# V weights by key head between the x tiles in the first stage of an attention and gate kernel

## The edit

V's weights are laid out by key head, so that each of the four transfers holds one head's weights for all input features; they are issued between the x tiles. A plan lists which (tile, head, number of heads) products follow the turning of each tile: tiles 0 to 2 are multiplied head by head, tile 3 partly, tiles 4 to 15 with all four heads at once. Each tile is turned directly before its own products. x comes in two half rows with a semaphore each; the reduced weights are issued after x tile 6 instead of 4; ScalarE runs one square root ahead of the first tile.

```diff
+FIRST_PLAN = [
+    (0, [(0, 0, 1)]),
+    (1, [(1, 0, 1), (0, 1, 1), (1, 1, 1)]),
+    (2, [(2, 0, 1), (2, 1, 1), (0, 2, 1), (1, 2, 1), (2, 2, 1)]),
+    (3, [(0, 3, 1), (1, 3, 1), (2, 3, 1), (3, 0, 4)]),
+] + [(t, [(t, 0, 4)]) for t in range(4, NT)]
+VPART = [p for _, ps in FIRST_PLAN for p in ps]
...
+        VADD_AT.setdefault(min(_t + 1, NT - 1), []).append(_i + _k)
...
+            x_load(0)
             e.dma_start(out=c_id[:], in_=i128).then_inc(s_id, 16)
-            e.dma_start(out=xs[1], in_=xb[128:256, :]).then_inc(s_x[1], 16)
-            for i in range(4):
-                e.dma_start(out=wv3[:, 8 * i:8 * i + 8, :].rearrange("p fc c -> p (fc c)"),
-                            in_=wvp[:, 4096 * i:4096 * (i + 1)]).then_inc(s_wv[i], 16)
+            wv_load(0)
+            x_load(1)
+            wv_load(1)
             for t in range(2, NT):
                 e.wait_ge(s_tr, 4 * (t - 1))
-                e.dma_start(out=xs[t % 2], in_=xb[128 * t:128 * t + 128, :]).then_inc(s_x[t % 2], 16)
-                if t == 4:
+                x_load(t)
+                if t < 4:
+                    wv_load(t)
+                if t == 6:
                     e.dma_start(out=law3.rearrange("p fc c -> p (fc c)"), in_=law).then_inc(s_law, 16)
...
                 for i in range(8):
+                    if i % 4 == 0:
+                        e.wait_ge(s_x[t % 2][i // 4], 16 * (t // 2 + 1))
                     e.bn_stats(bst[:, 6 * i:6 * i + 6], x[:, 512 * i:512 * i + 512])
...
-                if t >= 2:
-                    vadd(t - 2)
-            vadd(NT - 2)
-            vadd(NT - 1)
+                for i in VADD_AT.get(t, ()):
+                    vadd(i)
...
+            e.activation(c_scr[:], c_eps[:], AF.Sqrt, bias=c_eps[:], scale=1.0)
...
+            def value(i):
+                t, k, n = VPART[i]
                 e.wait_ge(s_tev, 4 * t + 4)
+                e.wait_ge(s_wv[k + n - 1], 16)
+                if i >= 2:
+                    e.wait_ge(s_vadd, i - 1)
                 for fc in range(32):
+                    mm = e.matmul(bank[4 + i % 2][:, 0:128 * n], tile_of(t)[:, fc, :], wv4[:, k:k + n, fc, :],
+                                  start=fc == 0, stop=fc == 31)
                 mm.then_inc(s_v, 1)
...
-            turn(0)
-            for t in range(NT):
-                if t + 1 < NT:
-                    turn(t + 1)
-                value(t)
+            for t, parts in FIRST:
+                if t is not None:
+                    turn(t)
+                for i in parts:
+                    value(i)
```

More of the change, by code:

```diff
@@ L106, in av_steps @@
     return [n - 3] if i >= 3 else []
+FIRST_PLAN = [
[4 rows of a table added]
+] + [(t, [(t, 0, 4)]) for t in range(4, NT)]
+VPART = [p for _, ps in FIRST_PLAN for p in ps]
+FIRST = []
+VADD_AT = {}
+_i = 0
+for _t, _ps in FIRST_PLAN:
+    FIRST.append((_t, list(range(_i, _i + len(_ps)))))
+    for _k in range(len(_ps)):
+        VADD_AT.setdefault(min(_t + 1, NT - 1), []).append(_i + _k)
+    _i += len(_ps)
 def build_nc():
@@ L138, in build_nc @@
         c_eps = SB("c_eps", [128, 1], F32)
+        c_scr = SB("c_scr", [128, 1], F32)
         kmx = SB("kmx", [128, 4], F32)
@@ L170, in build_nc @@
         kt = [b16(55808, 2048), b16(59904, 2048)]
-        wv3 = b16(0, 16384).rearrange("p (fc c) -> p fc c", c=512)
+        wv4 = b16(0, 16384).rearrange("p (k fc c) -> p k fc c", k=4, c=128)
         xs = [b16(32768, 4096), b16(40960, 4096)]
@@ L187, in build_nc @@
         s_cst, s_id, s_law, s_cs = sem("s_cst"), sem("s_id"), sem("s_law"), sem("s_cs")
-        s_x = [sem("s_x0"), sem("s_x1")]
+        s_x = [[sem(f"s_x{i}{j}") for j in range(2)] for i in range(2)]
         s_wv = [sem(f"s_wv{i}") for i in range(4)]
@@ L210, in _, with x_load, wv_load @@
         def _(e):
-            e.dma_start(out=xs[0], in_=xb[0:128, :]).then_inc(s_x[0], 16)
+            def x_load(t):
+                for j in range(2):
+                    e.dma_start(out=xs[t % 2][:, 2048 * j:2048 * j + 2048],
+                                in_=xb[128 * t:128 * t + 128, 2048 * j:2048 * j + 2048]).then_inc(s_x[t % 2][j], 16)
+            def wv_load(k):
+                e.dma_start(out=wv4[:, k, :, :].rearrange("p fc c -> p (fc c)"),
+                            in_=wvp[:, 4096 * k:4096 * k + 4096]).then_inc(s_wv[k], 16)
+            x_load(0)
             e.dma_start(out=c_id[:], in_=i128).then_inc(s_id, 16)
-            e.dma_start(out=xs[1], in_=xb[128:256, :]).then_inc(s_x[1], 16)
-            for i in range(4):
-                e.dma_start(out=wv3[:, 8 * i:8 * i + 8, :].rearrange("p fc c -> p (fc c)"),
-                            in_=wvp[:, 4096 * i:4096 * (i + 1)]).then_inc(s_wv[i], 16)
+            wv_load(0)
+            x_load(1)
+            wv_load(1)
             for t in range(2, NT):
                 e.wait_ge(s_tr, 4 * (t - 1))
-                e.dma_start(out=xs[t % 2], in_=xb[128 * t:128 * t + 128, :]).then_inc(s_x[t % 2], 16)
-                if t == 4:
+                x_load(t)
+                if t < 4:
+                    wv_load(t)
+                if t == 6:
                     e.dma_start(out=law3.rearrange("p fc c -> p (fc c)"), in_=law).then_inc(s_law, 16)
-            e.wait_ge(s_v, NT)
+            e.wait_ge(s_v, len(VPART))
             e.dma_start(out=wslot[0], in_=wblk[0]).then_inc(s_w[0], 16)
@@ L248, in _ @@
             e.dma_start(out=bvrow, in_=bvr.partition_broadcast(128)).then_inc(s_cst, 16)
-            e.wait_ge(s_vadd, NT)
+            e.wait_ge(s_vadd, len(VPART))
             for h in range(2):
@@ L272, in _, with vadd @@
             e.memset(c_eps[:], 1e-5).then_inc(s_ini, 1)
-            def vadd(t):
-                e.wait_ge(s_v, t + 1)
-                if t == 0:
+            bv3 = bvrow.rearrange("p (k c) -> p k c", c=128)
+            def vadd(i):
+                t, k, n = VPART[i]
+                e.wait_ge(s_v, i + 1)
+                if i == 0:
                     e.wait_ge(s_cst, 64)
-                e.tensor_tensor(vt4[:, t, :, 0:128], bank[4 + t % 2][:].rearrange("p (k c) -> p k c", c=128),
-                                bvrow.rearrange("p (k c) -> p k c", c=128), ALU.add).then_inc(s_vadd, 1)
+                e.tensor_tensor(vt4[:, t, k:k + n, 0:128],
+                                bank[4 + i % 2][:, 0:128 * n].rearrange("p (k c) -> p k c", c=128),
+                                bv3[:, k:k + n, :], ALU.add).then_inc(s_vadd, 1)
             for t in range(NT):
                 x = xs[t % 2]
-                e.wait_ge(s_x[t % 2], 16 * (t // 2 + 1))
                 for i in range(8):
+                    if i % 4 == 0:
+                        e.wait_ge(s_x[t % 2][i // 4], 16 * (t // 2 + 1))
                     e.bn_stats(bst[:, 6 * i:6 * i + 6], x[:, 512 * i:512 * i + 512])
@@ L497, in turn @@
                     mm.then_inc(s_tr, 1)
-            def value(t):
+            def value(i):
+                t, k, n = VPART[i]
                 e.wait_ge(s_tev, 4 * t + 4)
-                if t >= 2:
-                    e.wait_ge(s_vadd, t - 1)
+                e.wait_ge(s_wv[k + n - 1], 16)
+                if i >= 2:
+                    e.wait_ge(s_vadd, i - 1)
                 for fc in range(32):
-                    if t == 0 and fc % 8 == 0:
-                        e.wait_ge(s_wv[fc // 8], 16)
-                    mm = e.matmul(bank[4 + t % 2][:], tile_of(t)[:, fc, :], wv3[:, fc, :], start=fc == 0, stop=fc == 31)
+                    mm = e.matmul(bank[4 + i % 2][:, 0:128 * n], tile_of(t)[:, fc, :], wv4[:, k:k + n, fc, :],
+                                  start=fc == 0, stop=fc == 31)
                 mm.then_inc(s_v, 1)
-            turn(0)
-            for t in range(NT):
-                if t + 1 < NT:
-                    turn(t + 1)
-                value(t)
+            for t, parts in FIRST:
[3 more added lines that the diff above has]
+                    value(i)
             e.wait_ge(s_law, 16)
@@ L650 @@
         m["wblk"] = wblk
-        m["wvp"] = _cols(wv[:, p * 512:p * 512 + 512])
+        m["wvp"] = np.concatenate([_cols(wv[:, c:c + 128]) for c in range(p * 512, p * 512 + 512, 128)], 1)
         m["bq2"] = np.ascontiguousarray(bq[p * 2048:p * 2048 + 2048].reshape(NH, 128).T)
```

## The program it belongs to

```python
xn = layernorm(x)                                  # x: 4 x 2048 x 4096
q, k, v = xn@wq + bq, xn@wk + bk, xn@wv + bv       # 32 query heads, 8 key heads of 128
s = softmax(rope(q) @ rope(k).T / sqrt(128)) @ v   # each key head serves 4 query heads
base = xn @ W_base.T + b_base
w = sparsemax(xn @ W_router.T + b_router)          # 8 experts, rank 16
g = silu(base + sum_e w_e * ((xn @ A_e) @ B_e))
x = x + s * g
```

## Baseline

| | |
|---|---|
| time, median of 3 runs | 1765.83 us (1762.19 to 1889.3) |
| profiled execution, time / span of its slowest core | 1766.91 us / 1765.3 us |
| TensorE matmuls, busy over the span | 97% |
| V products (L506), 512 matmuls | 134.6 us, 429 ns of one |
| transposes (L496), 512 | 40.9 us; idle before them 46.4 us, ended by VectorE's L293 |
| x statistics (L285) | 77.5 us; idle before them 54.4 us, ended by the x transfers |
| copies of turned tiles (L441), 64 | 60.2 us, 1026 ns of one |
| TensorE's granted clock, 20 to 40 / 80 to 100 / 120 to 200 / 280 to 320 us | 0.83 / 0.93 / 0.81 / 1.00 |
| busy time of TensorE in 40 to 60 / 80 to 100 us | 5.23 / 12.06 of 20 us |

### One profiled run, no edit

How to read it: one execution, slowest core, us unless ns; L and a number is a source line. 1 busy time by engine, 2 the same in 40 slices (tenths; PEclk the granted TensorE clock), 3 DMA queues, 4 the chain that set the end, 5 groups by cost and what they waited for, 6 DMA issues and landing times.

```text
span 1765.3 us, 45531 instructions; the slowest of 8 cores (1747.3 to 1765.3 us)
## 1 busy us (share of the span) xinstructions
PE 1705.8 (97%) x17760; PEld 1192.5 (68%) x17760; DVE 572.5 (32%) x1437; ACT 894.5 (51%) x1332; POOL 85.0 (5%) x192
## 2 busy tenths in 40 slices
PE   3689999999999999999999999999999999999998
PEld 2345484868568686767586868585686767677777
DVE  3567526222232323231322222222313232323232
ACT  2234302454455656554455555544555565655566
POOL 1000000000000000000000000000000000000000
PEclk9888889999999999999999999999999999999999
DMA  9765251122232222221222222222222222222200
GB/s 152 116 99 96 48 90 25 39 50 46 46 61 52 56 50 52 51 56 38 49 52 50 52 50 52 50 52 52 58 48 56 52 51 50 52 50 51 50 31 32
DMA packets 30158, 99.90 MB, mean 57 GB/s; under 512 B 3840, under 2 KB 5888, under 8 KB 22656
## 3 DMA queue, kind: packets, MB, share of 16 engines
q0 software_dynamic: 8640, 62.10, 21.9%
q1 hardware_dynamic: 21312, 34.89, 6.1%
HBM read 142.29 MB, written 16.78 MB: 90 GB/s over the span
## 4 chain that ended last, share of the span: by engine, by line
PE 94%; DMA 3%; DVE 1%; issue 1%; ACT 0%; DVEq 0%; ACTq 0%; POOLq 0%
PE pb L545 31%; PE pb L541 27%; PE pb L557 13%; PE pb L573 12%; PE pb L506 6%; DMA ar<-xb 3%; PE pb L519 2%; PE pb L496 2%; PE pb L584 1%; DVE ar L285 1%; DVE ar L293 0%; ACT ar L453 0%; DVEq L286 0%; ACT L437 0%; DVE ar L287 0%
## 5 line engine op out<-in xcount | busy, mean ns | idle before, releaser
L453 ACT ACTIVATE ar<-pb,cneg 128x512 bf16<-128x512 f32 x1024 | 702.3, 687 | 620.4 <-PE pb L573 610.4
L545 PE MATMUL pb<-xnt,ar 128*128 128x512 bf16 x2560 | 639.5, 380 | 0.0
L541 PE MATMUL pb<-ar,xnt 128*128 128x128 bf16 x8192 | 551.0, 219 | 0.1
L541 PEld LDWEIGHTS pb<-ar,xnt 128*128 128x128 bf16 x8192 | 505.8, 98 | 57.3
L545 PEld LDWEIGHTS pb<-xnt,ar 128*128 128x128 bf16 x2560 | 250.2, 98 | 247.7 <-issue 6.0
L573 PE MATMUL pb<-ar 128*128 128x512 bf16 x1024 | 388.1, 379 | 0.0
L557 PE MATMUL pb<-vt,ar 128*128 128x129 bf16 x4096 | 379.2, 220 | 1.6 <-ACT ar L453 1.6
L557 PEld LDWEIGHTS pb<-vt,ar 128*128 128x128 bf16 x4096 | 288.5, 98 | 112.9 <-issue 2.3
L506 PE MATMUL pb<-ar,xnt 128*128 128x512 bf16 x512 | 134.6, 429 | 6.5 <-DMA ar<-wvp 6.5
L392 DVE TENSOR_REDUCE qmx<-pb 128x1 f32<-128x512 f32 x64 | 44.2, 691 | 231.4 <-PE pb L584 231.4
L506 PEld LDWEIGHTS pb<-ar,xnt 128*128 128x128 bf16 x512 | 54.4, 108 | 79.1 <-issue 64.7
(11 more groups left out here) (64 smaller groups left out, 660.3 us busy)
## 6 DMA issues: line engine op xcount, KB each, us to landing
ar<-wblk POOLq DMA_DIRECT2D x36, 1056.0 KB, 11.1
ar<-xb POOLq DMA_DIRECT2D x16, 1024.0 KB, 10.1
ar<-xr SPq DMA_DIRECT2D x64, 256.0 KB, 2.6
out<-ar SPq DMA_DIRECT2D x64, 256.0 KB, 2.8
ar<-wvp POOLq DMA_DIRECT2D x4, 1024.0 KB, 33.3
ar<-law POOLq DMA_DIRECT2D x1, 1088.0 KB, 17.8
ar<-bbr SPq DMA_DIRECT2D x16, 64.0 KB, 8.2
ar<-cosf POOLq DMA_DIRECT2D x1, 512.0 KB, 15.1
```

The costliest lines, as they stand in the source:

```text
L453: e.activation(exps[n % 4], bank[n % 3][:], AF.Exp, bias=cneg[:, u % 8:u % 8 + 1], scale=RSC).then_inc(s_exp, 1)
L541: mm = e.matmul(ps[:, 128 * (j // 33):128 * (j // 33) + 128], tile_of(t)[:, fc, :] if fc < 32 else hwT[:, 128 * t:128 * t + 128], wt[:, 12 ...
L545: mm = e.matmul(ps[:], wt[:, 128 * j:128 * j + 128], xn4[:, b, j, :], start=j == 0, stop=j == 31)
```

## Measured

Change in run time: +0.76%.

The changed kernel is slower by 0.8%: the ratio to the kernel before is 1.0076, with a 95% interval of 1.0059 to 1.0093. Ratios leave disturbed runs out, in which cores show a lower clock, while the median of all four runs of the kernel before (1822.97 us) holds two of them.

A forecast was written before the change was run, and what follows sets the result against it. Data waits bound the kernel until about 102 us, then gapless TensorE until 223.9; tiles 0 to 3 by 79 us plus 139 us for twelve end V near 218, some 6 us earlier: 1760 us, 8 in 10 between 1749 and 1783.

The forecast's parts named there:

- the gain at the start: Start of the V stage: interleaved weights and an earlier first tile finish tiles 0 to 3 at about 79 us, before 93.5.
- the pause: V stage, tiles 4 to 15: TensorE idles 2.5 us per tile between turn and product, waiting for ScalarE's copies.
- if the new pauses keep the clock up, a tile costs 11.6 us: V stage, tiles 4 to 15: 4.6 + 7.0 us each against gapless 10.5, twelve cost 139 us, stage ends near 218 us.
- the later stages: Stages behind the V projection: they keep their order; no gain or loss was priced for them.
- the rival: V stage: clock stays near 0.81 despite pauses, 13.3 us a tile, end near 241 us, 1783 us total; no chance given.

## Looking back

### Why the prediction was right in its parts and wrong in its sum

The forecast was 1760 us with 1749 to 1783 as its range, a small gain. The kernel took 1778.43 us: inside the range, but slower by 0.8% instead of a little faster.

**The main cause** of the slowdown is that the change gave up turning tile t+1 before multiplying tile t. TensorE then waits 2.87 us for ScalarE's copies in front of each product of tiles 4 to 15, and in eleven of the twelve products of the slowest core the clock falls to half for about 3 us, which makes 8.75 us out of 7.07. With the look-ahead put back and all else of the change kept, the kernel took 1737.76 us, 0.9931 of the kernel before; with the look-ahead alone taken from the kernel before, it took 1784.32 us, 1.0195 of it. With the order of the change kept, but each group of eight matmuls waiting for its own bank's copy only, it took 1738.52 us: so it is the pause that costs, and not the order itself.

**Right: the gain at the start, a little short.** The interleaved weights were to finish tiles 0 to 3 at about 79 us, against 93.5 before. They finished at 83.9. The first tile was turned 22.25 - 20.82 = 1.4 us earlier and not 3. TensorE still paused there for additions behind a normalization (4.70 and 2.95 us), which the forecast named, and some products in this stretch ran at half clock, which it left out (a mean clock of 0.75 from 55 to 60 us and of 0.70 from 75 to 80 us).

**Right: the pause.** It was to be 2.5 us for each of twelve tiles, since the copies start 0.7 us into the turn and take 3.76 us. It was 2.87 us; the product starts 101.78 - 96.96 = 4.82 us after the turn instead of 4.6.

**Wrong, the step that failed: "if the new pauses keep the clock up, a tile costs 11.6 us".** This was taken as the likelier case from one pair of rows, a turn and a product at full clock after a wait of 2.94 us. The new pauses did not keep the clock up: a tile cost 13.40 us, and the twelve 159 us instead of 139. These 20 us, with 5 us from the start, are the miss of the V stage, which was to end near 218 us and ended at 243.0. The forecast also left the later stages as they were; beside the slowest core of the kernel before, the reduced products gave back 5.4 us and the first matmuls of the main stage 1.8, so the time missed by 18 us and not by 25. The one product that did keep its clock (7.07 us) belongs to a tile of 189.13 - 177.41 = 11.72 us: the price was right for a case that came once in twelve. With the pause cut to 0.82 us the steady products took 7.07 us again, so a pause of that size left the clock up.

Why the pair of rows misled is not settled. Its wait stood in front of the turn, and the new one stands between turn and product. But one pair was little to go by: in the same execution of the kernel before, waits of 3.08 us (core 6) and 3.43 us (core 7) in front of a turn brought half clock, with turns of 3.19 and 3.57 us instead of 1.95, and one of 3.21 us (core 7) did not.

**Nearly right for another reason: the rival.** The way to the slower side was priced at 13.3 us a tile, a V stage to 241 us and 1783 us in all, by a clock that stays at 0.81. (79 us and twelve tiles at 13.3 make 239 us, so its own sum was 2 us too long.) The tile and the stage came out near it (13.40 and 243 us), but by 1.00 with stretches of 0.50. That the time fell inside the range is luck to this extent: the range reached to 1783 us for a reason that did not come. The difference shows behind the V stage: at 0.81 the reduced products would have taken 35.7 us again, and they took 30.3.

**What hid a part of the loss.** On the slowest core of the kernel before, the gapless stretch ran at 0.81, 10.5 us a tile, where the look-ahead at 1.00 needs 8.7. The pauses thus cost 2.9 us a tile against that core, and 4.7 against a gapless run at full clock. Cores 0 to 5 of that execution ran the stage so; core 6 stood near 1.00, ended the stage at 213.5 us and the whole at 1747.3, and against it the changed kernel loses 29.5 us in the stage and 29.5 us in all. On a chip where the kernel before took 1749.11 us, the same change made it slower by 1.8 to 2.1% instead of 0.8%. As far as that profile shows, the 0.8% is the loss beside a kernel that a lower clock had already slowed.

The Trainium skill, TensorE: Matmul & The Clock Gate, says in the section "Loop structure matters more than you think" that the loop nest decides whether matmuls stay at full clock; this case's traces agree, with 7.07 and 8.75 us for the same product, depending on where the loop waits.

### What to carry to other kernels

Where one engine's results go through another's copies before they are used again, put independent work between, or wait for each piece by itself: waiting for each bank won back as much as the look-ahead did (1738.52 and 1737.76 us). When a change brings such a pause to TensorE, price it twice, as the pause and as the same work at half clock behind it, and take the likelier case from several rows, on more than one core, with the pause in the same place. A new order for the start of a stage need not be the order of its steady part.

### What was not expected of the hardware

- A pause of 2.87 us in front of a product brought the clock from 1.00 to 0.50 in eleven of twelve products of the slowest core, and not always at the product's start: the product that began at 101.78 us was at 0.50 from 102 us on, but the one that began at 168.82 still ran at 1.00 until about 170.4, and then at 0.50 until about 173.5. With 0.82 us no steady product showed it.
- On the slowest core of the kernel before the clock stood at 0.81 from about 109 us until about 270 us, ten us behind the reduced products, and then at 1.00 in the main stage, which is as gapless. Pauses are not needed to keep 0.81 away: with the look-ahead put back, all eight cores ran the V stage busy for 79 to 80 of 80 us at 1.00. Nor is it one level for the chip: in another execution of that kernel cores 0, 1, 4 and 5 ran the stage at 1.00 and cores 2, 3, 6 and 7 at 0.81, all of them busy for 79.8 to 80 of 80 us. The Trainium skill, TensorE: Matmul & The Clock Gate, Part 1, tells of a peak-current limit of 13/16 of the clock, 81%, in dense all-core matmuls; the level agrees with 0.81, but its coming and going in this kernel does not follow from dense work alone. What sets it off was not tried and stays open.
